# Two float16 channel mixings placed back to back on TensorE, with the second mixing's second pair moved to another PSUM bank

## What was changed

In the steps whose next step mixes in float16, TensorE does both mixings right behind the second z, then both products m. The second pair of tile 1 (its second 64 rows) goes to the bank of the small results, where u stood before, and u has a bank for itself. ScalarE and VectorE split both tiles of x ahead of u. ScalarE takes both casts of h, then both squares of m, then the square of z. VectorE takes the low part of tile 0's h ahead of the bias of tile 1's z. GpSimd's program is the same.

```diff
         hz_ps = psum("hz_ps", [P, PAIRS, O])
-        hu_ps = psum("hu_ps", [P, PAIRS, O])
+        hs_ps = psum("hs_ps", [P, PAIRS, O])
         z1_ps = psum("z1_ps", [P, O])
-        two_banks = [hz_ps, hu_ps]
+        two_banks = [hz_ps, hs_ps]
...
-        u_ps = hu_ps[:, 1, 0:TILES * P]
-        small_ps = psum("small_ps", [P, O])
+        u_all_ps = psum("u_all_ps", [P, TILES * P])
+        u_ps = u_all_ps[:, :]
+        small_ps = hs_ps[:, 1, :]
         index_ps = small_ps[:, 0:tiles]
-        bound_ps = small_ps[:, tiles:tiles + TILES]
+        bound_ps = small_ps[:, O // PAIRS:O // PAIRS + TILES]
...
ScalarE's step
                 if has_next and mix_half(s + 1):
-                    split_x(0)
+                    for j in range(TILES):
+                        split_x(j)
                 if has_next:
                     split_u()
-                if has_next and mix_half(s + 1):
-                    split_x(1)
...
                     split_ht(0, s + 1)
-                    if out_late(s):
+                    if mix_half(s + 1):
+                        split_ht(1, s + 1)
                         square_m(0)
-                        split_ht(1, s + 1)
+                        square_m(1)
                         square_z(1)
                     else:
                         square_z(1)
                         square_m(0)
                         split_ht(1, s + 1)
-                    square_m(1)
+                        square_m(1)
                     all_roots()
...
VectorE's step
                 if has_next and mix_half(s + 1):
-                    split_x(0)
+                    for j in range(TILES):
+                        split_x(j)
                 dve.wait_ge(ut_hi_done, s + 1)
...
-                if has_next and mix_half(s + 1):
-                    split_x(1)
...
                 if has_next:
-                    add_bias(1)
-                    split_ht(0, s + 1)
+                    if mix_half(s + 1):
+                        split_ht(0, s + 1)
+                        add_bias(1)
+                    else:
+                        add_bias(1)
+                        split_ht(0, s + 1)
...
TensorE's mixing and step
-                    pe.wait_ge(ut_lo_done, s)
+                    pe.wait_ge(k_now_done, s - 1)
...
                     product_z(1)
                     mix_next(0)
+                    if mix_half(s + 1):
+                        mix_next(1)
                     product_m(0)
                     if isinstance(s, int) and s == 0:
                         sum_norms()
-                    mix_next(1)
+                    if not mix_half(s + 1):
+                        mix_next(1)
                     product_m(1)
```

## The program it belongs to

```python
def cond(x, condition, weights):            # "mixing": 32 channels of a batch by its own 32x32 matrix
    W = weights[condition]
    return jnp.einsum('bct,bcd->bdt', x, W)

def ffn(x, W, b, A, B, p_scores):           # x here is the mixed h
    z = jnp.einsum('bsd,od->bso', x, W) + b
    u = jnp.einsum('bsd,edr->ebsr', x, A)
    m = jnp.einsum('ebsr,ero,e->bso', u, B, p_scores)
    norm_z = jnp.linalg.norm(z, axis=-1, keepdims=True)
    norm_m = jnp.linalg.norm(m, axis=-1, keepdims=True)
    gamma = jnp.minimum(0.5 * norm_z / (norm_m + 1e-06), 1.0)
    return z + gamma * m

out = x + ffn(cond(x, itok, cond_weights), W, b, A, B, p_scores)    # x: 128 x 32 x 512, float32
```

## The kernel as it stood

| what | value |
|---|---|
| time before, median of 3 | 163.61 us |
| the profiled execution | 165.43 us |
| its span | 163.6 us |
| PE busy | 152.2 us (93%) |
| DVE busy | 126.2 us (77%) |
| ACT busy | 113.7 us (70%) |
| POOL busy | 84.8 us (52%) |
| PEclk, nearly all slices | 9 tenths or more |
| residual pairs of three steps begin on POOL at | 102.70, 111.63, 120.56 us |

### Its profile

How to read it: one execution, slowest core, us unless ns; L and a number is a source line. 1 busy time by engine, 2 the same in 40 slices (tenths; PEclk the granted TensorE clock), 3 DMA queues, 4 the chain that set the end, 5 groups by cost and what they waited for, 6 DMA issues and landing times.

```text
span 163.6 us, 4275 instructions
## 1 busy us (share of the span) xinstructions
PE 152.2 (93%) x1350; PEld 88.1 (54%) x1350; DVE 126.2 (77%) x307; ACT 113.7 (70%) x302; POOL 84.8 (52%) x128
## 2 busy tenths in 40 slices
PE   6899997999879999999999999999999999999930
PEld 2687885657534556454645455454645454554510
DVE  6979999896755968868695959687786969596664
ACT  3976895936549777777868696877777786957260
POOL 3524666958328374654728182836556381806330
PEclk9999999999999999999999999999999999999997
DMA  5985007039260342617162433435161705330113
GB/s 161 308 189 200 8 6 256 2 140 357 111 207 4 123 166 81 210 36 262 32 194 80 149 123 138 151 96 192 58 231 36 252 20 172 121 144 8 66 64 128
DMA packets 12587, 21.61 MB, mean 132 GB/s; under 512 B 1849, under 2 KB 2842, under 8 KB 12570
## 3 DMA queue, kind: packets, MB, share of 16 engines
q1 hardware_dynamic: 11034, 18.81, 33.4%
q0 software_dynamic: 960, 1.67, 3.9%
q10 hardware_dynamic: 576, 0.92, 1.7%
HBM read 11.96 MB, written 9.44 MB: 131 GB/s over the span
## 4 chain that ended last, share of the span: by engine, by line
PE 74%; DVE 10%; DMA 6%; issue 3%; ACT 2%; POOL 1%; SPq 1%; DVEq 0%; POOLq 0%; ACTq 0%
PE z_ps L1164 7%; PE z_ps L1166 7%; PE z_ps L1158 7%; PE hz_ps L1158 7%; PE hz_ps L1164 7%; PE hz_ps L1166 7%; PE m_ps L1202 5%; PE m_ps L1204 4%; PE m_ps L1203 4%; PE hu_ps L1191 3%; PE hu_ps L1189 3%; PE hu_ps L1190 3%; PE hu_ps L1063 3%; PE hz_ps L1063 3%; DMA b_raw<-in_b_lora 3%
## 5 line engine op out<-in xcount | busy, mean ns | idle before, releaser
L474 POOL TENSOR_TENSOR resid<-z_sb,x_sb 128x512 f32<-128x512 f32 x32 | 40.6, 1286 | 52.1 <-DVE x_lo L896 42.2
L601 ACT ACTIVATE z_squares<-z_sb 128x512 f32<-128x512 f32 x32 | 20.3, 635 | 13.4 <-DVE z_sb L908 10.4
L429 POOL DMA_INDIRECT mix<-mix_table,index_now x24 | 23.4, 976 | 8.1 <-issue 3.4
L1164 PE MATMUL z_ps<-w_lo,ht_hi 128*128 128x512 f16 (+1 forms) x64 | 24.4, 381 | 0.0
L1158 PE MATMUL z_ps<-w_hi,ht_hi 128*128 128x512 f16 (+1 forms) x64 | 24.4, 380 | 0.0
L1166 PE MATMUL z_ps<-w_hi,ht_lo 128*128 128x512 f16 (+1 forms) x64 | 24.3, 380 | 0.0
L950 DVE SCALAR_TENSOR_TENSOR out_sb<-m_ps,gam,resid 128x512 f32<-128x512 f32 x31 | 23.0, 746 | 0.1
L1158 PE MATMUL hz_ps<-w_hi,ht_hi 128*128 128x512 f16 (+1 forms) x60 | 22.8, 380 | 0.0
L1166 PE MATMUL hz_ps<-w_hi,ht_lo 128*128 128x512 f16 (+1 forms) x60 | 22.8, 380 | 0.0
L1164 PE MATMUL hz_ps<-w_lo,ht_hi 128*128 128x512 f16 (+1 forms) x60 | 22.8, 380 | 0.0
L606 ACT ACTIVATE m_squares<-m_ps 128x512 f32<-128x512 f32 x32 | 19.0, 595 | 3.4 <-PE m_ps L1204 3.3
(11 more groups left out here) (164 smaller groups left out, 321.3 us busy)
## 6 DMA issues: line engine op xcount, KB each, us to landing
x_sb<-in_x SPq DMA_DIRECT2D x32, 256.0 KB, 2.9
out<-out_sb SPq DMA_DIRECT2D x31, 256.0 KB, 2.0
mix_table<-spread SPq DMA_DIRECT2D x4, 256.0 KB, 3.1
w_raw<-in_w_t ACTq DMA_DIRECT2D x3, 256.0 KB, 3.0
mix<-mix_table,index_now POOLq DMA_INDIRECT x24, 2.5
w_raw<-in_w_t SPq DMA_DIRECT2D x1, 256.0 KB, 4.9
a_raw<-in_a_t SPq DMA_DIRECT2D x1, 256.0 KB, 5.3
bias_all<-in_bias SPq DMA_DIRECT2D x1, 256.0 KB, 4.6
```

What stands on the lines that cost most here:

```text
L429: nc.gpsimd.indirect_dma_start(out=mix16[par][j][:, :, :, :].rearrange("p h n c -> p (h n c)"), out_offset=None, in_=table16, in_offset=ba ...
L474: nc.gpsimd.tensor_tensor(resid[par][j][:, :], z_sb[j][:, :], x_sb[q][j][:, :], ALU.add)\
L601: nc.scalar.activation(z_squares[j][:, :], z_sb[j][:, :], ACT.Square, accum_out=sumsq[:, 0, j:j + 1]).then_inc(z_squared[j], 1)
L1164: nc.tensor.matmul(z_ps[j], h_hi[:, k, rows_j], wt_lo[:, k, :], start=False, stop=False)
```

## Timing with the edit

Change in run time: +5.4%.

| | before | after |
|---|---|---|
| median of the executions | 163.50 us | 173.05 us (172.31 to 175.83) |
| span of the profiled execution | 163.6 us | 170.4 us |
| mean step, from the starts of twelve first mixings | 8.93 us | 9.72 us |
| PE busy | 152.2 us | 154.2 us |
| DVE busy | 126.2 us | 134.1 us |

The ratio is 1.054 (95% interval 1.049 to 1.059): slower. Eleven steps that are each 0.79 us longer make 8.7 us, so the loss lies in the steps that the change touches. (The two spans differ by 6.8 us only because the profiled execution of before begins its first float16 mixing at 48.40 us and the one of after at 46.56.) An execution now and then takes some per cent longer than the others of its kernel, as the one of 175.83 us here; the times in this document are medians of all executions, and the ratios leave such ones out.

What follows compares the result with a forecast made beforehand. The prediction took TensorE to bound the kernel where the change acts. From 163.50 us, a loss of 1.2 to 2.9 us over eleven steps, less 0.2 at the end, led to 165.2 us, range 161.9 to 166.8.

Steps and rivals of the forecast that it cites:

- the late bias of tile 1's z: VectorE's bias behind tile 0's low part of h delays GpSimd's second residual, gathers and cast: steps 9.05 to 9.2 us.
- the handover from VectorE to GpSimd: From the bias's end to GpSimd's second residual; no size given, residual starting about 104.6 to 104.7 instead of 103.95.
- the handover from GpSimd to TensorE: At the bound's matmul: sums ready at 108.5 to 108.6, TensorE getting them loaded at 108.55 to 108.7.
- the 0.62 us that lay between them before: Before the change, GpSimd's cast ended at 107.82 and TensorE took it at 108.44, counted as 0.62 us to spare.
- The other terms: On GpSimd after the bias: 1.25 us for the second residual, 2.4 us from its end to the cast.
- TensorE, 0.2 us earlier now: One switch into and one out of 64-row mixing saved per step, about 0.10 us each; alone 2.4 us over twelve.
- a loss of 0.1 to 0.27 us in each of eleven steps: The loop through the bound's matmul takes 9.05 to 9.2 us against 8.93, together 1.2 to 2.9 us.

## Looking back

### Why the prediction was wrong

The prediction was slower, 165.2 us (161.9 to 166.8); the kernel took 173.05 us. The direction held, but only part of the loss came by the mechanism that was named: the loss between the medians is 9.5 us, where 1.6 us was forecast. One cause was missing, one term was too small, and one saving didn't come.

The main cause of the loss is the new place of two operations of VectorE. In TensorE's new order and banks, with the bias of tile 1's z back in its old place and the small product `back` moved ahead of GpSimd's residual adds, the kernel took 164.28 us, the same as the kernel before (ratio 1.000, 0.996 to 1.004). The steady step, 8.93 us before, was then 8.92 us; it was 9.49 us with only the small product `back` late, 9.41 us with only the bias of tile 1's z late, and 9.72 us with both, which is the change.

**Left out: VectorE's small product `back`.** It is the larger of the two costs (0.57 against 0.49 us a step, each alone), and the prediction has no term for it. In the kernel before, `back` (128x4, two operands from SBUF) stands right behind the second low part of x and starts 0.17 us ahead of GpSimd's first residual add, which waits for that low part. The change puts the low part of u in between, and `back` starts 0.17 us behind the start of the add. It took 0.15 us before and 1.12 us after: in ten of the twelve steps it ended 0.01 to 0.02 us behind the residual add. In the two steps in which it started 0.06 us ahead of the add it took 0.15 us, and the step that followed was 9.4 us and not 9.8. With `back` alone moved late in the kernel before, the time rose by 2.6% (168.92 us against 164.76); with it moved early in the changed kernel, the steps fell from 9.72 to 9.41 us. The Trainium skill, SBUF — State Buffer, section "Who interferes with whom", states the rule: VectorE's second SBUF input comes through a port that it shares with GpSimd, and of two such instructions the one that starts later is blocked for the whole of the other. By that rule, the trace agrees: the bias and the low part of h, each with one operand from PSUM, ran at their usual 0.73 to 0.75 and 0.68 us beside the same adds. The prediction followed what waits for the bias; it didn't ask what else would run at the new time of each operation that moved.

**Right in kind, too small: the late bias of tile 1's z.** The prediction had the bias behind the low part of h put off the second residual, the two gathers, the cast, the bound's matmul and through it the next step, for steps of 9.05 to 9.2 us. With the bias moved alone, in the kernel before, TensorE did wait at the bound's matmul, but 0.50 us; the steps were 9.41 us and the time 3.0% more (170.63 us, ratio 1.020 to 1.039). The term that was mis-sized is the handover from VectorE to GpSimd. The prediction's times leave about 0.1 us between the end of the bias and the start of the residual that waits for it; the runs show 0.34 to 0.35 us. A second one is the handover from GpSimd to TensorE: 0.05 to 0.1 us was counted from the end of the cast to the bound's matmul, and 0.14 to 0.15 us was measured wherever TensorE waited, so that the 0.62 us that lay between them before held less than 0.5 us to spare. Some 0.24 and 0.07 us, once a step, are the difference between 9.1 and 9.4. The other terms held: 1.27 us for the residual, 0.15 to the gathers, 2.27 from there to the cast.

**Wrong: "TensorE, 0.2 us earlier now".** The change was to save one switch into and one out of the 64-row mixings, 0.2 us a step. It does so only if the second mixing can start at once, and for that it needs tile 1's low part of x 0.36 us behind the start of the first mixing, where the second mixing started 1.21 us behind it before. With the bias put back, `back` ahead of the adds and TensorE's new order kept, the step was 8.92 us, nothing saved; the second mixing started 0.54 us after the first. With its wait for that low part taken away as well (it then used tile 0's), it started 0.36 us after, the step was 8.73 us and the kernel 1.8% faster than before. So the size of the term was right and its condition wasn't met: VectorE's low part ended 0.08 us ahead of need, and TensorE started 0.25 us after that end.

**The sum.** The prediction added a loss of 0.1 to 0.27 us in each of eleven steps (by these bounds 1.1 to 3.0 us, where it wrote 1.2 to 2.9), and the change lost 0.79. The two costs overlap: behind the late bias's order VectorE waits some 0.5 us for ScalarE's cast of h anyway, and `back` spends a part of its 1.12 us in that wait. So it adds 0.38 us to a step there (9.78 against 9.40) and 0.71 us where the bias comes first (9.62 against 8.91). Eleven times 0.79 us is 8.7 us; the ratio of 1.054 on 163.50 us is 8.8 us.

Not tried: which of `back`'s two operands matters, and a form of it that reads one operand from PSUM. That the shared port is what holds it is therefore the Trainium skill's reading of these numbers; that it is held by the residual add, to the end of it, is what the runs show.

### What to carry to other kernels

When an order changes, list for each moved instruction of VectorE with two SBUF operands what GpSimd does at its new time; small ones too, since a 128x4 product of 0.15 us was held here for 0.97 us more by a residual add and cost 2.6% of the kernel by its place alone. An engine that looks idle (GpSimd is busy half of the time here) can still have less than half a microsecond to spare at the one point where the loop closes: follow its program order through to the operation that feeds the next step. A saving on the bounding engine counts only if its inputs come earlier by as much, handover included.

### What the runs showed of the hardware

- A 128x4 `tensor_tensor` of VectorE with both operands in SBUF took 0.15 us alone and up to 1.12 us when it began 0.17 us into a 1.27 us `tensor_tensor` of GpSimd. The add kept its 1.27 us. Who came first decided: begun 0.06 us ahead of the add, the product took 0.15 us. A product of 128x2 with two SBUF operands took up to 0.35 us instead of 0.22 when it began in the last third of an add, and ended 0.01 to 0.03 us behind it.
- When VectorE's `back` began during the first of two adds that follow each other at once, it ran at the end of the first, not of the second.
- A handover is not one number: GpSimd followed VectorE by 0.08 us at one place and by 0.34 us at another, where the chain lists three entries of its sequencer in between; TensorE followed VectorE by 0.25 us at the second mixing, and GpSimd by 0.14 to 0.15 us at the bound's matmul.
- Two 64-row mixings of 24 matmuls that stand side by side start 0.36 us apart; each one alone has 0.46 us from its first matmul to the next 128-row one.
